# Four layout changes in a fused linear-attention and mixture-of-experts kernel: load queues, per-chunk layernorm statistics, transposed copies on ScalarE

**Profile.** One profiled execution on the slowest core, in us unless ns is written; L12 is line 12 of the kernel. 1 busy time (PEld: TensorE's weight loads), 2 busy tenths in 40 slices (PEclk: granted clock), 3 DMA queues, 4 the chain that ended last, 5 costly groups with the idle time before them and its releaser, 6 DMA issues.

```text
span 3914.8 us, 44130 instructions; the slowest of 8 cores (3882.6 to 3914.8 us)
## 1 busy us (share of the span) xinstructions
PE 3131.6 (80%) x18304; PEld 1515.2 (39%) x18304; DVE 1095.2 (28%) x1380; ACT 606.4 (15%) x985; POOL 138.6 (4%) x171
## 2 busy tenths in 40 slices
PE   1987569999188767999919876899991987589998
PEld 0443324444044334444404433444440443344443
DVE  3223512222131343222222235322213223522221
ACT  2443100000133320000014332000002443100000
POOL 0000000000000000000000000000000000000000
PEclk8988679999598777999959977899995988689999
DMA  9031591111500032111150003211115001321111
GB/s 225 34 65 44 92 236 22 17 17 22 177 1 7 38 138 83 22 17 18 21 177 1 20 35 140 76 17 18 21 17 177 1 22 44 129 76 17 22 17 22
DMA packets 71077, 229.58 MB, mean 59 GB/s; under 512 B 9250, under 2 KB 21538, under 8 KB 65634
## 3 DMA queue, kind: packets, MB, share of 16 engines
q0 software_dynamic: 38768, 75.71, 12.0%
q1 hardware_dynamic: 32114, 151.04, 10.8%
HBM read 159.76 MB, written 92.27 MB: 64 GB/s over the span
## 4 chain that ended last, share of the span: by engine, by line
PE 78%; DVE 7%; DMA 6%; ACT 3%; issue 3%; SPq 2%; another core or an unknown queue 1%; DVEq 0%; POOL 0%; ACTq 0%; POOLq 0%
PE pb L127 75%; DMA xres<-x 3%; PE pbt L127 3%; DVE q_s L127 2%; SPq L127 2%; DVE attB L127 2%; ACT q_s L127 2%; DMA we<-scr_we 1%; DMA sel<-sel 1%; ACT attA L127 1%; DVE r_all L127 1%; DVE lnx L127 1%; DVE st L127 0%; ACT ktmp L127 0%
## 5 line engine op out<-in xcount | busy, mean ns | idle before, releaser
L127 PE MATMUL pb<-we,lhsT_lo 128*128 128x512 bf16 x4096 | 903.9, 382 | 11.3 <-DMA we<-scr_we 10.4
L127 PE MATMUL pb<-we,lhsT_hi 128*128 128x512 bf16 x4096 | 894.5, 379 | 0.0
L127 PEld LDWEIGHTS pb<-we,lhsT_lo 128*128 128x128 bf16 x4096 | 397.7, 98 | 515.1 <-issue 51.8
L127 PEld LDWEIGHTS pb<-we,lhsT_hi 128*128 128x128 bf16 x4096 | 400.9, 98 | 483.2
L127 PE MATMUL pb<-wkv_s,lnx 128*128 128x512 bf16 x2048 | 449.3, 382 | 28.2 <-DMA gb_s<-gb 28.2
L127 ACT ACTIVATE q_s<-xres 128x1024 bf16<-128x1024 f32 x128 | 135.2, 1056 | 1918.5 <-DMA xres<-x 1641.8
L127 PE MATMUL pbt<-ident,q_s 128*128 128x128 bf16 x1024 | 102.6, 273 | 386.7 <-DVE q_s L127 374.5
L127 DVE TENSOR_TENSOR lhsT_hi<-lnx,z 128x4096 bf16<-128x4096 bf16 x64 | 146.7, 2292 | 691.3 <-PE pb L127 691.3
L127 DVE TENSOR_TENSOR lhsT_lo<-lnx,z 128x4096 bf16<-128x4096 bf16 x64 | 146.7, 2292 | 630.9 <-PE pb L127 630.5
L127 PEld LDWEIGHTS pb<-wkv_s,lnx 128*128 128x128 bf16 x2048 | 201.1, 99 | 269.7 <-issue 34.5
L127 PE MATMUL pb<-wp_s,attA 128*128 128x512 bf16 x1024 | 272.7, 414 | 25.1 <-ACT attA L127 25.1
(11 more groups left out here) (69 smaller groups left out, 1308.9 us busy)
## 6 DMA issues: line engine op xcount, KB each, us to landing
we<-scr_we SPq DMA_DIRECT2D x24, 2048.0 KB, 17.2
out<-xres SPq DMA_DIRECT2D x64, 512.0 KB, 2.6
out<-otmp POOLq DMA_DIRECT2D x128, 256.0 KB, 5.1
xres<-x POOLq DMA_DIRECT2D x8, 2048.0 KB, 27.8
xres<-x SPq DMA_DIRECT2D x8, 2048.0 KB, 35.4
we<-ew POOLq DMA_DIRECT2D x8, 2048.0 KB, 25.0
scr_we<-we SPq DMA_DIRECT2D x8, 2048.0 KB, 27.2
wkv_s<-scr_wkv SPq DMA_DIRECT2D x12, 1024.0 KB, 22.8
```

Of the source, the lines that this page charges most:

```text
L127: last = getattr(eng, name)(*a, **kw)
```

**Timings so far.**

| what | value |
|---|---|
| median of 3 runs | 3921.45 us (3916.45 to 3977.52) |
| the profiled execution, its own time | 3916.45 us |
| its span on the slowest core | 3914.8 us |
| TensorE matmul busy | 3131.6 us (80%) |
| VectorE busy | 1095.2 us (28%) |
| ScalarE busy | 606.4 us (15%) |
| mean granted TensorE clock, cores | 0.885 to 0.892 |
| moved by DMA | 229.58 MB |
| chain that ended last | TensorE 78%, VectorE 7%, DMA 6%, ScalarE 3%, issue 3%, SyncE queue 2% |

**Task.**

```python
x = x + attn(layernorm(x))
x = x + ffn(layernorm(x))

# attn, 16 heads of 64
q = exp(-0.5 * (x @ Wq.T) ** 2)
k = exp(-0.5 * (x @ Wk.T) ** 2)
v = x @ Wv.T
kv = einsum('bhnd,bhne->bhde', k, v)
z = 1 / (einsum('bhnd,bhd->bhn', q, k.sum(2)) + 1e-6)
out = einsum('bhnd,bhde,bhn->bhne', q, kv, z) @ Wproj.T + b_proj

# ffn: all 8 experts are computed, weighted by a top-2 softmax of the gate
logits = x @ gate_w.T + gate_b
score = softmax(where(in_top2, logits, -inf))
out = sum_e score[e] * (x @ expert_w[e] + expert_b[e])
```

**Patch.** Four things are changed.

1. Loads from the second batch on. All four chunks of x are issued by SyncE (before: chunks 0 and 2 by SyncE, 1 and 3 by GpSimd; this holds for the first batch also), and each is followed by one quarter of the k/v weights (before, the order on SyncE was the four quarters, wq, wp, then x). wq and wp are issued by ScalarE.
2. The chain of small layernorm operations (mean, variance, rstd, negm) is run per chunk, right behind the chunk's statistics, in both layernorms (before: once for all 16 tiles, behind all statistics).
3. In the second layernorm ScalarE copies the transposed tiles from PSUM to lnx, where VectorE did.
4. The users of scoresT wait for their group of four tiles.

```diff
@@ emit_weight_loads (b > 0)
-                k.wait(eng, "sync", "s_scr", self._scr_total)
-                for fc in range(NFC):
...
-                    i = k.inc(eng.dma_start(vw, vs), f"s_wkv{fc}", 16)
...
+            def fqp(eng):
+                for r in ["wq_s", "wp_s"]:
+                    k.wait_rw(eng, "scalar", r)
...
+                k.wait(eng, "scalar", "s_scr", self._scr_total)
                 k.inc(eng.dma_start(k.wq_s.ap(), k.dr["scr_wq"]), "s_wls", 16)
                 i = k.inc(eng.dma_start(k.wp_s.ap(), k.dr["scr_wp"]), "s_wls", 16)
...
+            self.on("scalar", fqp)
+    def emit_wkv_reload(self, fc):
...
+        def f(eng, fc=fc):
+            if fc == 0:
+                k.wait_rw(eng, "sync", "wkv_s")
...
+            i = k.inc(eng.dma_start(vw, vs), f"s_wkv{fc}", 16)
...
+        self.on("sync", f)
@@ emit_ln_stats
         for ch in range(self.cfg["NCH"]):
             self.emit_ln_stats_chunk(ch)
-        self.emit_ln_chain()
+            self.emit_ln_chain(ch)
@@ emit_ln_chain: the same operations, on the columns of one chunk
-    def emit_ln_chain(self):
+    def emit_ln_chain(self, ch):
+        sl = slice(ch * TPC, (ch + 1) * TPC)
+        ln = f"lnstat{ch}"
...
-            k.inc(eng.activation(k.rstd.ap(), k.varc.ap(), AF.Ln), "s_sc")
+            k.wait_w(eng, "scalar", ln)
+            k.inc(eng.activation(
+                k.rstd.ap()[:, sl], k.varc.ap()[:, sl], AF.Ln), "s_sc")
@@ emit_ln_t
-    def emit_ln_t(self, ch):
+    def emit_ln_t(self, ch, ev="vector"):
...
+                if ev == "vector":
+                    i = k.inc(eng.tensor_copy(dst, srcv), sem)
+                else:
+                    i = k.inc(eng.copy(dst, srcv), sem)
@@ emit_batch
-            qname = "sync" if ch % 2 == 0 else "gpsimd"
...
-            self.on(qname, f_x)
+            self.on("sync", f_x)
+            if b > 0 and ch < NFC:
+                self.emit_wkv_reload(ch)
@@ ahead of the gate
-        self.emit_ln_chain()
...
-                self.emit_ln_t(ch)
+                self.emit_ln_t(ch, ev="scalar")
@@ z8 and expert matmuls
-                k.wait_w(eng, "tensor", "scoresT")
+                k.wait_w(eng, "tensor", f"scoresT_g{t // 4}")
```

More of the change, by code:

```diff
@@ L364, in f @@
                         "s_wl", 16)
-            else:
-                k.wait(eng, "sync", "s_scr", self._scr_total)
-                for fc in range(NFC):
[L368 to L371, removed]
-                    i = k.inc(eng.dma_start(vw, vs), f"s_wkv{fc}", 16)
-                    k.note_w(f"wkv_fc{fc}", f"s_wkv{fc}", i)
-                    k.note_w("wkv_s", f"s_wkv{fc}", i)
+        if b == 0:
+            self.on("gpsimd", f)
+        else:
+            def fqp(eng):
+                for r in ["wq_s", "wp_s"]:
+                    k.wait_rw(eng, "scalar", r)
+                for r in ["wq_s", "wp_s"]:
+                    self.deps_w[r] = {}
+                    self.deps_r.pop(r, None)
+                k.wait(eng, "scalar", "s_scr", self._scr_total)
                 k.inc(eng.dma_start(k.wq_s.ap(), k.dr["scr_wq"]), "s_wls", 16)
@@ L378, in f @@
                 k.note_w("wp_s", "s_wls", i)
-        self.on("sync" if b > 0 else "gpsimd", f)
+            self.on("scalar", fqp)
         def f2(eng):
@@ L397, in emit_weight_loads @@
         self.on("gpsimd", f2)
+    def emit_wkv_reload(self, fc):
+        k = self
+        c = self.cfg
+        DT, FC = c["DT"], c["FC"]
+        def f(eng, fc=fc):
+            if fc == 0:
+                k.wait_rw(eng, "sync", "wkv_s")
+                self.deps_w["wkv_s"] = {}
+                self.deps_r.pop("wkv_s", None)
+            k.wait(eng, "sync", "s_scr", self._scr_total)
+            vw = k.wkv_s.ap().rearrange(
+                "p (t n) -> p t n", t=DT)[:, :, fc * FC:(fc + 1) * FC]
+            vs = k.dr["scr_wkv"].rearrange(
+                "p (t n) -> p t n", t=DT)[:, :, fc * FC:(fc + 1) * FC]
+            i = k.inc(eng.dma_start(vw, vs), f"s_wkv{fc}", 16)
+            k.note_w(f"wkv_fc{fc}", f"s_wkv{fc}", i)
+            k.note_w("wkv_s", f"s_wkv{fc}", i)
+        self.on("sync", f)
     def emit_expert_load(self, e, b):
@@ L522, in emit_ln_chain @@
         inv_d = 1.0 / D
+        sl = slice(ch * TPC, (ch + 1) * TPC)
+        ln = f"lnstat{ch}"
         def f_v2(eng):
[L525 to L529, removed]
+            k.wait_w(eng, "vector", f"s1c{ch}")
+            k.wait_w(eng, "vector", f"s2c{ch}")
+            k.wait_rw(eng, "vector", ln)
+            sv = k.st2.ap()[:, ch * TPC * 2:(ch + 1) * TPC * 2].rearrange(
+                "p (t x) -> p t x", x=2)
             k.inc(eng.tensor_scalar(
-                k.mean.ap(), sv[:, :, 0:1].squeeze(2),
+                k.mean.ap()[:, sl], sv[:, :, 0:1].squeeze(2),
                 scalar1=inv_d, scalar2=None, op0=ALU.mult), "s_v")
@@ L534, in f_v2 @@
             k.inc(eng.tensor_tensor(
-                k.mtmp.ap(), k.mean.ap(), k.mean.ap(), op=ALU.mult), "s_v")
+                k.mtmp.ap()[:, sl], k.mean.ap()[:, sl],
+                k.mean.ap()[:, sl], op=ALU.mult), "s_v")
             k.wait(eng, "vector", "s_v", k.cnt("s_v"))
             k.inc(eng.scalar_tensor_tensor(
-                k.varc.ap(), sv[:, :, 1:2].squeeze(2), inv_d,
-                k.mtmp.ap(), op0=ALU.mult, op1=ALU.subtract), "s_v")
+                k.varc.ap()[:, sl], sv[:, :, 1:2].squeeze(2), inv_d,
@@ L540, in f_v2 @@
+                k.mtmp.ap()[:, sl], op0=ALU.mult, op1=ALU.subtract), "s_v")
             k.wait(eng, "vector", "s_v", k.cnt("s_v"))
             i = k.inc(eng.tensor_scalar(
-                k.varc.ap(), k.varc.ap(),
+                k.varc.ap()[:, sl], k.varc.ap()[:, sl],
                 scalar1=float(c["EPS"]), scalar2=None, op0=ALU.add), "s_v")
[L544 to L547, removed]
+            k.note_w(ln, "s_v", i)
@@ L548, in emit_ln_chain @@
+            k.note_r(f"s1c{ch}", "s_v", i)
+            k.note_r(f"s2c{ch}", "s_v", i)
         self.on("vector", f_v2)
         def f_s2(eng):
-            k.wait_w(eng, "scalar", "lnstat")
-            k.inc(eng.activation(k.rstd.ap(), k.varc.ap(), AF.Ln), "s_sc")
+            k.wait_w(eng, "scalar", ln)
+            k.inc(eng.activation(
+                k.rstd.ap()[:, sl], k.varc.ap()[:, sl], AF.Ln), "s_sc")
             k.wait(eng, "scalar", "s_sc", k.cnt("s_sc"))
             i = k.inc(eng.activation(
-                k.rstd.ap(), k.rstd.ap(), AF.Exp, scale=-0.5), "s_sc")
@@ L556, in f_s2 @@
-            k.note_w("lnstat", "s_sc", i)
+                k.rstd.ap()[:, sl], k.rstd.ap()[:, sl],
+                AF.Exp, scale=-0.5), "s_sc")
+            k.note_w(ln, "s_sc", i)
         self.on("scalar", f_s2)
         def f_v3(eng):
-            k.wait_w(eng, "vector", "lnstat")
+            k.wait_w(eng, "vector", ln)
             i = k.inc(eng.scalar_tensor_tensor(
-                k.negm.ap(), k.mean.ap(), -1.0,
-                k.rstd.ap(), op0=ALU.mult, op1=ALU.mult), "s_v")
-            k.note_w("lnstat", "s_v", i)
+                k.negm.ap()[:, sl], k.mean.ap()[:, sl], -1.0,
+                k.rstd.ap()[:, sl], op0=ALU.mult, op1=ALU.mult), "s_v")
@@ L575, in f_n @@
             def f_n(eng, t=t, m=m):
-                k.wait_w(eng, "vector", "lnstat")
+                k.wait_w(eng, "vector", f"lnstat{t // self.cfg['TPC']}")
                 k.wait_w(eng, "vector", f"x{t}")
@@ L593, in emit_ln_t @@
         ns = max(1, (c["DT"] * c["CH"]) // D)
+        sem = "s_v" if ev == "vector" else "s_sc"
         for t in [ch * TPC + m for m in range(TPC)]:
@@ L613, in f_v4 @@
                 bank = 6 + (t % 2)
-                k.wait_w(eng, "vector", f"bank{bank}")
-                k.wait_rw(eng, "vector", f"lnx{ch}")
+                k.wait_w(eng, ev, f"bank{bank}")
+                k.wait_rw(eng, ev, f"lnx{ch}")
                 dst = k.lnx.ap().rearrange("p (dt s) -> p dt s", dt=DT)[
@@ L619, in f_v4 @@
                     "p (dt n) -> p dt n", n=128)
[L620 to L624, removed]
+                if ev == "vector":
+                    i = k.inc(eng.tensor_copy(dst, srcv), sem)
+                else:
+                    i = k.inc(eng.copy(dst, srcv), sem)
+                k.note_r(f"bank{bank}", sem, i)
+                k.note_w(f"lnx{ch}", sem, i)
+                k.note_w(f"lnxT{t}", sem, i)
+            self.on(ev, f_v4)
     def emit_batch(self, b):
@@ L644, in emit_batch, with f_x @@
         for ch in range(NCH):
-            qname = "sync" if ch % 2 == 0 else "gpsimd"
-            def f_x(eng, ch=ch, qname=qname):
+            def f_x(eng, ch=ch):
                 tiles = [ch * TPC + m for m in range(TPC)]
                 for t in tiles:
-                    k.wait_rw(eng, qname, f"x{t}")
-                k.wait_rw(eng, qname, "ffnA")
+                    k.wait_rw(eng, "sync", f"x{t}")
+                k.wait_rw(eng, "sync", "ffnA")
                 for t in tiles:
@@ L662, in f_x @@
                     k.note_w(f"x{t}", f"s_x{ch}", i)
```

(8 more changed lines are left out.)

**After the run.** The edit hardly moved the run time (-0.32%).

| kernel | median of its runs | ratio to before (95% interval) |
|---|---|---|
| before | 3918.54 us (13 runs) | 1 |
| changed | 3906.73 us (11 runs) | 0.9968 (0.9957 to 0.998) |

The changed kernel is faster by 0.32%, which is 12.5 us of 3918.5 (7.8 to 16.8 by the interval). That is clear of noise, and 3906.7 us lies inside the forecast range of 3840 to 3920 us. In this and all later comparisons the executions in which one die ran at a lower granted clock are left out.

The account below looks back on a forecast made before the run. The prediction saw the change acting where TensorE stands still, between batches waiting for 16 MB of loads, then the statistics. Its sum was 3921 - 69 - 5 + 30 = 3877 us; it predicted 3880 us, range 3840 to 3920.

Parts of the forecast that it names:

- The term for the boundaries: Between two batches: first k/v product near 1065 instead of 1088.5 us, saving about 23 us, three times, 69 us.
- The loss in attention: Attention stage: ScalarE waits for VectorE's reductions before the next chunk's q; 2.5 us at 12 places, 30 us lost.
- The idea that the loads as a whole would end where they ended before: Between two batches: the bytes stay the same, so the loads still end at about 1052 us.
- The rival that x is late since it is issued late: Between batches, from a follow-up: waiting for accumulating stores shifts all x loading; 17 us return three times, 50 us less.
- The first batch: First batch: fewer bytes on GpSimd's queue may bring some 5 us.
- The copies on ScalarE and the finer waits: Second layernorm's copies and waits on scoresT: change next to nothing; expert weights still start after the last transpose.
- The strongest way to the other side: Hardware queues share DMA engines; last x chunk lands at 1065 or later, 5 us saved per batch, 30 lost; about 3935 us.
- the likeliest case: Between two batches: last x chunk lands about 1048 us, ahead of the last weight quarter; first product starts near 1065.

**Why the prediction was right in kind and wrong in size.**

The main cause of the measured outcome is a gain and a loss of like size. Between two batches there is a boundary, from the last expert matmul to the first k/v product. The three boundaries became 37.6 us shorter (269.5 to 231.9 us, mean of the cores), and the attention stage 27.5 us longer, since in it ScalarE waits for VectorE's reductions with the next chunk's q standing in PSUM. Putting that one part of the change alone into the kernel before cost 24.6 us of attention (860.7 against 836.1 us), and moving it behind the next chunk's q gave 23.7 us back (863.6 to 839.9). The forecast was added up as 69 us won at the boundaries, 5 won in the first batch and 30 lost in attention, 44 us in all, and rounded to 3880 us. That is 38 us less than the 3918.5 measured before, and the measured gain is 12.5 us (7.8 to 16.8). The term for the boundaries failed: 37.6 us in place of 69.

1. **The loss in attention: the mechanism right, the sum in part by luck.** Forecast were 30 us from 12 places at 2.5 us, measured are 27.5 us in all. The mechanism is the one named: an idle ScalarE for 4.47 us, squares and exponentials that begin 5 us later, and attention matmuls that stand behind the last of them. But these matmuls came only 1.45 us later at each place (17.2 us after the q product's start in place of 15.75), which makes 17 us. The forecast took 1.32 us for each pair of square and exponential, the time of one pair by itself; with q waiting in PSUM they followed each other every 1.21 us. The other 10 us are a part that the forecast hadn't: behind the q product each of the 16 chunks took 0.6 us longer (36.5 to 37.2), with 1.3 us more of it at the lower clock (granted 0.50). The Trainium skill, in "PSUM — Partial Sum Buffer", section "Engine vs sequencer instructions", says that the queues of ScalarE and VectorE are strictly first in, first out. The trace agrees: the squares of q, whose input was in PSUM, started 0.11 us after the start of the second rstd operation, behind 4.47 us of idle ScalarE.

2. **The boundaries: wrong in size, and this is the step that failed.** The prediction took one boundary of the slowest core, 96.9 us from the last expert matmul (991.6) to the first product (1088.5), put the new start at 1065, which is 73.4 us after the last expert matmul, rounded the difference to 23 us and took it three times. Both ends were off:
   - The boundary before was a long one. Means of the three, over eight cores, are 269.5 us in all, or 89.8 each, where the forecast stood on 3 x 96.9 = 290.7. That is 21 us of gain that never was there to win.
   - The last x chunk was expected at 1048, 56.4 us after the last matmul, and its statistics began at 61.1. From there on the estimate was good (17 us forecast, 16.2 measured). Forecast for the three were 220.2 us, measured 231.9: another 12 us.
   
   Together that is the gap between the 70.5 us before rounding and the 37.6 measured. On the slowest cores, which set the kernel's time, the three boundaries went from 280.9 to 239.7 us: there the base was 10 us too long and the new start 20 us too early.

   The idea that the loads as a whole would end where they ended before was right: in the mean the last of x and the k/v weights landed 63.4 us after the last expert matmul before and 63.8 after the change. But the forecast had put that end at 60.4 us (1052), although in the very boundary that it read the statistics waited for x until 1057.06, and the last chunk (chunk 2, where the forecast took chunk 0 for the last) landed at 1061.9, which is 70.3 us. What the change won, 12.5 us per boundary, is 2.5 us of earlier landing (the last x chunk at 60.9 us in place of 63.4) and 10 us of statistics that no longer stand behind it: from its landing to the first product it took 26.4 us before and 16.4 us after.

3. **Why the last chunk lands late.** The prediction had the last x chunk land 4 us ahead of the end of the loads; it landed 2.9 us ahead of it. That the two lie so close comes from the order of the loads: the change puts three of the four quarters of the k/v weights between the x chunks, and wq and wp on a second queue beside them, so 15 of the 16 MB are still moved before the last chunk of x is complete. The statistics of all four chunks stand ahead of the first normalisation, so it is the last chunk that counts. With all x issued ahead of the quarters, the bytes the same, the last chunk's statistics began at 47.4 us in place of 61.1, the boundaries fell to 190.3 us, and the kernel reached 0.9872 (0.9843 to 0.9901) of before. With wq and wp held back behind x, the statistics began at 50.1 us and the boundaries took 198.4 us.

4. **The rival that x is late since it is issued late: falls.** x is issued 18.2 us after the last expert matmul, behind the accumulating stores of the output. With this wait, and a second one on GpSimd's small bias loads, taken away, SyncE issued the first chunk and quarter within 1 us, but the second chunk's issue then held it for 21.2 us, and the boundaries took 231.5 us in place of 231.9. The Trainium skill, in "DMA: Bandwidth & Descriptors", section "Queues, rings and completion order", says that a DMA engine serves the queues that have work in turn, a packet each. The runs agree as far as they show it: x could be issued 20.0 us after the stores were handed over with wq and wp beside them, and 6.4 us after with wq and wp held back.

5. **The first batch: wrong in sign.** Forecast were 5 us won by fewer bytes on GpSimd's queue; measured are 5.0 us lost (83.7 to 88.7 to the first product). The last load on GpSimd's queue, for which the first product waits, came no sooner, at about 84 us; the DMA engines were nearly always busy before and after (share 0.99 and 0.97 in the first 100 us of one core). x, which was complete at 34 us and had its layernorm hidden behind that queue, is now complete at 73 us. The k/v weights themselves landed at about 44 us in place of 58, but the wait for the whole set makes nothing of it.

6. **The copies on ScalarE and the finer waits: right.** That they would change next to nothing is borne out by the stage from the projection to the first expert matmul, which went from 308.3 to 309.9 us. No run took either of them alone.

7. **The strongest way to the other side** (a time of 3935 us) had the last x chunk land at 1065 or later, 73.4 us after the last expert matmul, with 5 us saved per boundary. It didn't come: in the mean of the 24 boundaries the last chunk's statistics began 61.1 us after the last matmul, between the 56.4 of the likeliest case and those 73.4 and nearer the first, and 12.5 us were saved per boundary. In one boundary of the slowest core it was 65.9 us.

**What to carry to other kernels.**

Ask of every small operation that is moved earlier what stands behind it in each engine's queue: half a microsecond of work that waits for another engine holds up all that could have run. Order loads by what the first use needs in full, not in turns; here the order of the same 16 MB was worth 42 us, and starting it 18 us earlier was worth nothing. The likely reason, argued and not shown by itself, is that other bytes that had to come filled the time. And take the base of a gain from all its places and cores, not from one.

**What the runs showed of the hardware that I had not expected.**

**A third level of TensorE's clock.** In the kernel in which each x chunk waits only for its own memory, the first batch's k/v stage took 154.9 us in the mean of the cores, against 137.0 in the changed kernel, with the instructions of that stage unchanged and the edit not touching the first batch. Six of its cores took about 160 us and cores 0 and 1 took 138. Windows of core 6, first that kernel, then the changed one (stretch, length, busy time and count of PE, PEld, DVE, ACT, POOL, granted clock, DMA share, GB/s):

```profile
100.00:262.00 162.00, 153.80 (x1119) 73.94 (x1130) 23.39 (x35) 60.73 (x102) 1.82 (x2) 0.82 0.15 30
```

```profile
100.00:235.00 135.00, 127.32 (x1111) 65.68 (x1110) 23.38 (x35) 57.57 (x96) 1.83 (x2) 0.99 0.13 33
```

About as many matmuls take 27 us longer at a granted clock of 0.82 than at 0.99 (full speed, 2.4 GHz); the lower level of 1.2 GHz would show as 0.50. Six of the eight cores showed 0.81 from 130 to 170 us; on all of them TensorE had stood idle through the first loads and then run dense k/v matmuls. The Trainium skill, in "TensorE: Matmul & The Clock Gate", section "Seeing it yourself", tells of a limiter that takes a die to 13/16 of its clock under dense matmuls. The 0.81 agrees with that ratio, but here it held only some cores of a die: cores 2 and 3 showed 0.81 and cores 0 and 1 of the same die 0.96, and that 0.96 is a mean of 1.00 with a few microseconds near 0.50, as windows of core 0 in that execution show:

```profile
95.00:155.00 60.00, 55.73 (x505) 28.74 (x509) 8.48 (x10) 25.96 (x43) 0.00 (x0) 1.00 0.18 63
157.00:160.00 3.00, 2.73 (x19) 1.79 (x19) 2.36 (x4) 0.00 (x0) 0.00 (x0) 0.53 0.03 5
161.00:240.00 79.00, 74.98 (x595) 37.42 (x600) 10.12 (x18) 38.06 (x63) 1.82 (x2) 1.00 0.22 34
```

The clock records of the eight traces have 0.81 in six, and in none from the kernel before or the changed kernel. It came on both cores of a pair (0 and 1, 2 and 3, 4 and 5, or 6 and 7), early in the run, for 127 to 162 us in all. What sets it off isn't shown. It costs such a core about 22 us of the whole kernel's time, which is more than most of the differences looked for here, and is why the stages of the trace are compared here beside the totals.

**A load of a few bytes can hold up megabytes.** The bias load on GpSimd's queue took 23.3 us from issue to landing, standing behind two stores of 256 KB (20.3 us) on the same queue while two other queues moved weights and x, and SyncE waited 26.9 us for it. As a rule of this kernel, no large load should wait for such a one, though here taking it away too brought the boundaries from 236.5 us only back to 231.5, no better than the changed kernel's 231.9.
